# The head of an eight-core, two-layer attention and expert kernel: other queues, order and engines for the first transfers and splits

## The diff under test

Transfers: SyncE now issues x, the context, the context part of W, the key/value part, the query part; then it waits for rope, rows and mask, and issues the output part of W and five small tables. ScalarE issues identity, vectors, rope, rows and mask. `rope` and `mask` move from `RP` to `XS`. Splits: for group 0 ScalarE takes W hi (and `ident_r`, `mask_r`), VectorE takes W lo; for group 1 ScalarE takes W hi and GpSimd still W lo. VectorE clears its two tiles ahead of everything, and the rope tables of the keys (index 1) come before those of the queries. `late_consts` (q_ln to r0) moves from step 0 of group 0 to step 2 of the last group.

```diff
@@ -272,4 +272,4 @@
         SQB = (TV[:, 1, :], RP[:, 512:1024])
-        rope = RP[:, 0:512].rearrange("p (k t d) -> p k t d", k=2, t=TT)
-        mask = RP[:, 512:1024].rearrange("p (t n) -> p t n", t=TT)
+        rope = XS[:, 0:512].rearrange("p (k t d) -> p k t d", k=2, t=TT)
+        mask = XS[:, 512:1024].rearrange("p (t n) -> p t n", t=TT)
@@ -311,5 +311,6 @@
         first_kv_in, ctx_loaded, loaded = sem("first_kv_in"), sem("ctx_loaded"), sem("loaded")
+        first_ckv_in, rope_loaded, mask_loaded = sem("first_ckv_in"), sem("rope_loaded"), sem("mask_loaded")
         ctx_hi, ctx_lo, consts = sem("ctx_hi_ready"), sem("ctx_lo_ready"), sem("consts")
         own_copied, stored = sem("own_copied"), sem("stored")
-        LOADS, N_CONSTS, EARLY_CONSTS = 9, 18, 10
+        LOADS, N_CONSTS, EARLY_CONSTS = 5, 18, 10
         L0 = {n: sem(f"attn0_{n}") for n in ATTN0_SEMS}
@@ -378,12 +379,12 @@
             sp.dma_start(X[:, :, :], x_d).then_inc(x_loaded, 16)
-            sp.dma_start(vec[:, :], vec_d).then_inc(vec_loaded, 16)
-            sp.dma_start(W_raw[:, 0:Q0], wg_d[0, :, 0:Q0]).then_inc(first_kv_in, 16)
             sp.dma_start(ctx_raw[:, :, :], ctx_d).then_inc(ctx_loaded, 16)
-            sp.dma_start(ident[:, :], ident_d).then_inc(ident_loaded, 16)
+            sp.dma_start(W_raw[:, CKV0:KV0], wg_d[0, :, CKV0:KV0]).then_inc(first_ckv_in, 16)
+            sp.dma_start(W_raw[:, KV0:Q0], wg_d[0, :, KV0:Q0]).then_inc(first_kv_in, 16)
             sp.dma_start(W_raw[:, Q0:O0], wg_d[0, :, Q0:O0]).then_inc(L0["w_in"], 16)
-            for t, d in ((rows[:, :, :], rows_d), (rope[:, :, :, :], rope_d), (mask[:, :, :], mask_d),
-                         (r0_raw[:, :, :], router0_d), (r1[:, :, :], router1_d), (inv[:, :], inv_d),
+            sp.wait_ge(rope_loaded, 32)
+            sp.wait_ge(mask_loaded, 16)
+            sp.dma_start(W_raw[:, O0:GW], wg_d[0, :, O0:GW]).then_inc(L0["wo_in"], 16)
+            for t, d in ((r0_raw[:, :, :], router0_d), (r1[:, :, :], router1_d), (inv[:, :], inv_d),
                          (RS[:, 7, 0:E0], desc_d), (mu[:, :], mu_d)):
                 sp.dma_start(t, d).then_inc(loaded, 16)
-            sp.dma_start(W_raw[:, O0:GW], wg_d[0, :, O0:GW]).then_inc(L0["wo_in"], 16)
@@ -862,5 +863,3 @@
                 act.wait_ge(L0["raw"], n + 1)
-                if n == 1:
-                    act.wait_ge(consts, EARLY_CONSTS)
-                elif n >= 2:
+                if n >= 2:
                     act.wait_ge(L0["sums"], n - 1)
@@ -899,5 +898,26 @@
+            def w_hi0(g, part):
+
+                a, z = ((Q0, O0), (KV0, Q0), (CKV0, KV0))[part]
+                if g == 0 and part > 0:
+                    act.wait_ge((first_kv_in, first_ckv_in)[part - 1], 16)
+                else:
+                    act.wait_ge(L0["w_in"], 16 * (g + 1))
+                nc.scalar.activation(W.hi[:, a:z], W_raw[:, a:z], ACT.Copy).then_inc(L0["w_hi"], 1)
+
+            act.dma_start(ident[:, :], ident_d).then_inc(ident_loaded, 16)
+            act.dma_start(vec[:, :], vec_d).then_inc(vec_loaded, 16)
+            act.dma_start(rope[:, :, :, :], rope_d).then_inc(rope_loaded, 16)
+            act.dma_start(rows[:, :, :], rows_d).then_inc(rope_loaded, 16)
+            act.dma_start(mask[:, :, :], mask_d).then_inc(mask_loaded, 16)
+            act.wait_ge(ident_loaded, 16)
+            nc.scalar.activation(ident_r[:, :], ident[:, :], ACT.Copy).then_inc(consts, 1)
             act.wait_ge(ctx_loaded, 16)
             nc.scalar.activation(ctxT.hi[:, :, :], ctx_raw[:, :, :], ACT.Copy).then_inc(ctx_hi, 1)
+            w_hi0(0, 2)
             split_rows(norms[0])
+            w_hi0(0, 1)
+            w_hi0(0, 0)
+            act.wait_ge(mask_loaded, 16)
+            nc.scalar.activation(mask_r[:, :, :], mask[:, :, :], ACT.Copy).then_inc(consts, 1)
             act.wait_ge(vec_loaded, 16)
@@ -918,4 +938,7 @@
             t_vec0(0, 2)
+            w_hi0(1, 0)
             t_vec0(0, 0)
+            w_hi0(1, 1)
             t_vec0(0, 1)
+            w_hi0(1, 2)
             for g in range(GROUPS0):
@@ -1204,6 +1227,3 @@
                 a, z = ((Q0, O0), (KV0, Q0), (CKV0, KV0))[part]
-                if g == 0 and part > 0:
-                    dve.wait_ge(first_kv_in, 16)
-                else:
-                    dve.wait_ge(L0["w_in"], 16 * (g + 1))
+                dve.wait_ge(L0["w_in"], 16 * (g + 1))
                 nc.vector.tensor_copy(W.hi[:, a:z], W_raw[:, a:z]).then_inc(L0["w_hi"], 1)
@@ -1309,2 +1329,4 @@
             def late_consts():
+                dve.wait_ge(vec_loaded, 16)
+                dve.wait_ge(loaded, 16 * LOADS)
                 nc.vector.tensor_scalar(q_ln[:, 0:4], vec[:, V_QLN:V_QLN + 4], HEAD_SCALE, None, ALU.mult)\
@@ -1327,6 +1349,13 @@
+            def first_lo(part):
+
+                a, z = ((Q0, O0), (KV0, Q0), (CKV0, KV0))[part]
+                dve.wait_ge(L0["w_hi"], nth_split(0, part))
+                nc.vector.tensor_tensor(W.lo[:, a:z], W_raw[:, a:z], f32(W.hi[:, a:z]), ALU.subtract)\
+                    .then_inc(L0["w_lo"], 1)
+
+            nc.vector.memset(f32(PT.hi[:, :, KEY_TILES - 1, 0:P]), 0.0).then_inc(consts, 1)
+            nc.vector.memset(f32(PT.lo[:, :, KEY_TILES - 1, 0:P]), 0.0).then_inc(consts, 1)
             dve.wait_ge(x_loaded, 16)
             norm_rows(norms[0], X, XN)
-            split_part(0, 2)
-            split_part(0, 1)
             dve.wait_ge(ctx_hi, 1)
@@ -1334,13 +1363,8 @@
                 .then_inc(ctx_lo, 1)
+            first_lo(2)
             split_rows(norms[0])
-            split_part(0, 0)
-            dve.wait_ge(vec_loaded, 16)
-            dve.wait_ge(ident_loaded, 16)
-            dve.wait_ge(loaded, 16 * (LOADS - 1))
-            nc.vector.tensor_copy(ident_r[:, :], ident[:, :]).then_inc(consts, 1)
-            nc.vector.tensor_copy(mask_r[:, :, :], mask[:, :, :]).then_inc(consts, 1)
-
-            nc.vector.memset(f32(PT.hi[:, :, KEY_TILES - 1, 0:P]), 0.0).then_inc(consts, 1)
-            nc.vector.memset(f32(PT.lo[:, :, KEY_TILES - 1, 0:P]), 0.0).then_inc(consts, 1)
-            for j in range(2):
+            first_lo(1)
+            first_lo(0)
+            dve.wait_ge(rope_loaded, 32)
+            for j in (1, 0):
                 row = rows[:, j:j + 1, :]
@@ -1366,3 +1390,2 @@
             front0(0, 1)
-            split_part(1, 0)
             t_hi0(0, 0)
@@ -1370,4 +1393,2 @@
             back0(0, 1)
-            split_part(1, 1)
-            split_part(1, 2)
             def max0(g, u):
@@ -1405,2 +1426,3 @@
                         turned0_lo(0, 1)
+                    if (g, s) == (GROUPS0 - 1, 2):
                         late_consts()
@@ -1857,4 +1879,2 @@
             norm_rows(norms[0])
-            for part in (2, 1, 0):
-                split_part(0, part)
             projected0(0, 3)
```

## The program it belongs to

```python
x = x + L0_xattn(layernorm(x), ctx, wq, wk, wv, wo, wk_ctx, wv_ctx, q_norm_w, k_norm_w)
x = x + L0_ffn(layernorm(x), Wr, Win, Wout)          # 8 experts, top 2
x = x + L1_xattn(layernorm(x), ctx, ...)             # fp8 round trips, 8 groups
x = x + L1_ffn(layernorm(x), gate_w, ..., inv_map)   # 64 routes, 8 groups

def L0_xattn(x, h_ctx, ...):                         # 16 heads, 4 kv heads, head size 128
    q, k, v = x @ wq, x @ wk, x @ wv
    k_ctx, v_ctx = h_ctx @ wk_ctx, h_ctx @ wv_ctx    # 512 context rows, no rope
    q, k, k_ctx = rms_norm(q, q_w), rms_norm(k, k_w), rms_norm(k_ctx, k_w)
    q, k = q*cos + rotate_half(q)*sin, k*cos + rotate_half(k)*sin
    scores = q @ concat(k_ctx, k).T * scale + causal_mask
    return (softmax(scores) @ concat(v_ctx, v)) @ wo
```

## Where the time went without the edit

| | us |
|---|---|
| median of 3 runs | 418.68 |
| range | 417.98 to 427.79 |
| profiled execution | 419.47 |
| its span, slowest core (core 2) | 417.3 |
| spans of the 8 cores | 412.6 to 417.3 |
| granted TensorE clock, 8 cores | 0.91 to 0.92 |
| busy PE / DVE / ACT / POOL | 339.2 / 310.3 / 249.2 / 170.9 |

### One profiled run, no edit

The page is one execution under the profiler, slowest core; times in us unless marked ns, Lnnn a source line. Parts: engine busy times, 40 slices in busy tenths (PEclk is TensorE's granted clock), DMA queues, the critical chain, the costliest instruction groups (busy, mean ns, idle before and its releaser), DMA issues.

```text
span 417.3 us, 6678 instructions; the slowest of 8 cores (412.6 to 417.3 us)
## 1 busy us (share of the span) xinstructions
PE 339.2 (81%) x2274; PEld 295.8 (71%) x2274; DVE 310.3 (74%) x754; ACT 249.2 (60%) x475; POOL 170.9 (41%) x205
## 2 busy tenths in 40 slices
PE   0846795996998998987699996889999999862597
PEld 0724684986997897887599995567787778641375
DVE  2589999588788968663678967977889888714862
ACT  1332566765677777765368854666778676532363
POOL 2398687256536422002000002246566665613125
PEclk9975898899899999999599999699999999877589
DMA  7810201200004001002144544114442241305200
GB/s 202 268 45 1 102 2 50 102 0 2 2 0 152 1 2 52 0 2 101 20 166 132 214 146 165 29 71 153 152 150 76 91 167 62 119 1 197 102 2 6
DMA packets 8865, 34.50 MB, mean 83 GB/s; under 512 B 1472, under 2 KB 2048, under 8 KB 7424
## 3 DMA queue, kind: packets, MB, share of 16 engines
q1 hardware_dynamic: 8832, 34.08, 24.1%
HBM read 33.95 MB, written 0.07 MB: 81 GB/s over the span
## 4 chain that ended last, share of the span: by engine, by line
PE 48%; DVE 24%; issue 12%; POOL 5%; ACT 4%; DMA 4%; SPq 2%; DVEq 0%; POOLq 0%; ACTq 0%
PE PS L184 11%; PE PS L185 10%; PE PS L186 10%; PE PS L551 3%; PE PS L669 3%; PE PS L681 3%; DVE PT_lo L1301 2%; DVE KN L1278 2%; POOL rr L1816 2%; DMA mu<-in_mask_up 2%; DMA W_raw<-in_w_groups 2%; DVE MX L1377 2%; DVE KN L1288 2%; DVE KN L1277 1%; SPq L387 1%
## 5 line engine op out<-in xcount | busy, mean ns | idle before, releaser
L908 ACT ACTIVATE prob<-PS,NM,RQ 128x640 f32<-128x640 f32 (+1 forms) x32 | 30.0, 937 | 11.2 <-DVE NM L1380 11.0
L894 ACT ACTIVATE prob<-prob,RC 128x640 f32<-128x640 f32 (+1 forms) x32 | 28.2, 882 | 12.9 <-DVE RC L1296 12.8
L1816 POOL TENSOR_TENSOR rr<-vv,vec 128x2 f32<-128x2 f32 (+1 forms) x44 | 33.8, 769 | 3.4
L1558 DVE TENSOR_SCALAR KN<-KN,mv,rr 128x128 f32<-128x128 f32 (+1 forms) x64 | 31.8, 546 | 3.1 <-POOL rr L1816 3.0
L1301 DVE TENSOR_TENSOR PT_lo<-PS,PT_hi 128x640 fp32r<-128x640 f32 (+1 forms) x32 | 28.4, 887 | 7.2 <-ACT PT_hi L888 7.1
L1377 DVE TENSOR_REDUCE MX<-PS 128x1 f32<-128x640 f32 (+1 forms) x32 | 28.2, 882 | 4.9 <-PE PS L542 4.8
L551 PE MATMUL PS<-ident,prob 128*128 128x128 f32 x176 | 26.0, 285 | 7.0 <-DVE PT_lo L1301 7.0
L184 PE MATMUL PS<-W_hi,ctx_hi 128*128 128x256 f32 x96 | 29.5, 307 | 2.1 <-DVE ctx_lo L1333 1.2
L184 PE MATMUL PS<-PT_hi,V_hi 128*128 128x256 f32 x96 | 29.7, 309 | 1.4 <-DVE PT_lo L1301 1.3
L1799 POOL TENSOR_SCALAR ln_v<-mv 128x2 f32<-128x2 f32 (+1 forms) x4 | 0.8, 190 | 71.2 <-DVE mv L1187 71.2
L184 PE MATMUL PS<-W_hi,QT_hi 128*128 128x256 f32 (+2 forms) x96 | 29.1, 303 | 0.3 <-DVE QT_lo L1765 0.3
(11 more groups left out here) (270 smaller groups left out, 1222.4 us busy)
## 6 DMA issues: line engine op xcount, KB each, us to landing
W_raw<-in_w_experts SPq DMA_DIRECT2D x8, 1024.0 KB, 5.7
W_raw<-in_w_groups SPq DMA_DIRECT2D x14, 512.0 KB, 6.4
W_raw<-in_w_groups SPq DMA_DIRECT2D x8, 768.0 KB, 5.5
W_raw<-in_w_groups SPq DMA_DIRECT2D x3, 1024.0 KB, 6.0
W_raw<-in_w_experts SPq DMA_DIRECT2D x5, 608.0 KB, 5.3
W_raw<-in_w_groups SPq DMA_DIRECT2D x8, 256.0 KB, 5.6
XS<-in_w_experts SPq DMA_DIRECT2D x2, 608.0 KB, 4.0
V<-in_w_experts SPq DMA_DIRECT2D x1, 608.0 KB, 4.9
```

What stands on the lines that cost most here:

```text
L894: nc.scalar.activation(p, p, ACT.Copy, scale=RC[:, u % 4, 0:1]).then_inc(L0["pnorm"], 1)
L908: nc.scalar.activation(probs[t][:, 0:w], PS[:, base:base + w], ACT.Exp, bias=NM[:, u % 4, 0:1], scale=RQ[:, col:col + 1], accum_out=SM[:, ...
L1558: last = nc.vector.tensor_scalar(kn[:, m, :], raw[:, m, :], mv[0:rows_, n % 2, m, 0:1], rr[0:rows_, n % 2, m:m + 1], ALU.subtract, ALU.mult)
L1816: nc.gpsimd.tensor_tensor(root, vv[0:rows_, n % 2, 0:blocks], minus_half[0:rows_, :].broadcast_to([rows_, blocks]), ALU.pow).then_inc(L["r ...
```

## On the chip

Run time went down by 0.92%.

The changed kernel takes 414.49 us (median of 4 runs, 414.11 to 415.34), the kernel before 418.46 us beside it. The ratio is 0.9908, interval 0.9883 to 0.9933: 0.9% faster, which is (1 - 0.9908) x 418.46 = 3.9 us, with 2.8 to 4.9 by the interval. Some runs of any of these kernels take about 10 us more (of the kernel before one in four, 427.79 us), and all ratios, intervals and averages here leave them out. The profiled execution took 415.34 us; its slowest core is core 4, with a span of 413.6 us against 417.3.

A forecast was written before the change was run, and what follows sets the result against it. Where the change acts, VectorE's instruction order and one late transfer were taken to set the pace, not TensorE. Terms: 4.5 + 1.5 + 1.5 - 1 + 0.5 = 7 us; 418.7 - 7 = 411.7 us, range 408.0 to 415.5.

The forecast's parts named there:

- the head: Start of the kernel up to the first sum of squares: 4.5 us sooner, carried unchanged through VectorE's chain to first scores.
- The first sum of squares: VectorE holds ctx_lo, three W lo and the tables by about 15.2 us, so this start, 19.73 us before, gains 4.5.
- The wait for the small tables goes: VectorE's 3.85 us wait ahead of building the rope tables disappears, as part of the 4.5 us gain.
- The first projection: Context split near 7.5 us instead of 9.69; with group 0's W lo on VectorE, the start gains 1.6 us, no more.
- W hi off VectorE: 2.92 us leaves the path between scores and row maximum; about 1.5 us shows, since the maximum then waits for scores.
- The late constants: 2.3 us of VectorE work leaves the second unit: 1.5 us gained there, about 1 us charged in the last group.
- The clock: Some TensorE work falls at the higher clock, for about half a microsecond.
- The way to a slower end: ScalarE's group 1 W hi waits 4 us ahead of query transposes, plus 2.3 us of constants in last group: 417.5 us.

The follow-up runs named there:

- the new head alone: Changed kernel with late constants and group 1's W hi back on VectorE; new transfers, queues, group 0's splits and narrow waits stay: 0.9984 against the kernel before.

## Afterwards

### Why the prediction was right in direction and too high in size

The forecast was 7 us, 411.7 in a range of 408.0 to 415.5; measured were 3.9 us and 414.49, inside the range near its slow end. The main cause of the measured 3.9 us is work that left VectorE between the first query batches and the second row maximum: the W hi casts of group 1, which went to an idle ScalarE, and the late constants, which went to the last group. With both put back and the whole new head kept, the kernel gained 0.7 us (ratio 0.9984, interval 0.9965 to 1.0003); 3.2 of the 3.9 us were gone. By the span of the median core, averaged over the runs, they are 2.4 of 3.4 us (410.76 to 413.20, with 414.14 before). The forecast had it the other way round: 4.5 of its 7 us were to come from the head.

- **The first sum of squares was to come 4.5 us sooner; this is the step that failed.** Median over the cores it came 1.2 us sooner (18.19 to 17.01), slowest core against slowest core 2.0. Three things were wrong in it. The base was the slowest core's row, 19.73 us; the median core was 1.5 us ahead of it, so that part was never there to gain. That VectorE would be done with the splits and the tables by 15.2 us left out when the query part of W arrives: at 14.03 us on the slowest core, so that VectorE idled 1.58 us and finished its tables at 17.7 us. With the tables ahead of that split the first sum came at 15.56 us. And the shift was to carry through unchanged, which held only for the small one (with the new head alone 1.7 us at the first sum, 1.7 at the fourth, 1.8 at the 301st matmul). Of the further 1.5 us that the tables ahead of the split gave the first sum, 1.0 us reached the last matmul, since the second sum then waited 1.39 us for TensorE's second batch.
- **"The wait for the small tables goes" was right, and worth less than its 3.85 us.** In the kernel before, with VectorE waiting only for the three tables that it needs, the wait ended early and the kernel gained nothing (0.9998): VectorE's next cast took 2.33 us instead of 0.23, beside a subtraction of 2.37 us on GpSimd. With that cast and the mask's on ScalarE and the two clears first, the first rope product took 2.22 us, and the kernel gained 1.7 us (0.9960); by the median core 1.0 us, as much as the whole new head alone.
- **The first projection was to start 1.6 us sooner** and starts 0.8 us sooner (median of the cores, 12.24 to 11.42). The context came as expected, with its split at 7.65 us in the median against 7.5 forecast, but the vectors, moved behind the identity in ScalarE's queue, landed at 7.2 to 8.7 us, where before they landed at 3.8 (2.6 us after their issue at 1.17). The normalised x waited for them and stood ahead of the context's lo part on VectorE. With all transfers put back in the old order the first projection started at 13.20 us, later than in the kernel before, and the kernel still gained 3.3 us (0.9921): the start of the first projection is not where the gain comes from. The Trainium skill's page "DMA: Bandwidth & Descriptors", section "Issuing engines are not separate DMA queues", says that transfers started by different engines interleave on the same DMA engines, and that a second queue saves only the time of issuing. The 0.5 us between the two arrangements doesn't speak against it, but they differ in the order of the transfers as well, so no run here tests the second queue alone.
- **W hi off VectorE was counted as 1.5 us.** Putting it back in the kernel that already had the constants back cost 2.1 us by the times, 1.0 us by the median core, and in the traces 1.9 us at the first row maximum and 0.6 to 1.0 us behind it: the right size. It was on the path. The two casts took 2.92 us, and without them the first row maximum had to wait 1.26 us for the scores, which leaves about 1.7 of the 2.92.
- **The late constants were counted as 1.5 us gained and 1 us paid later.** The gain was there (net 1.1 us by the times, 1.5 by the median core, 1.8 to 2.1 by the traces), but nothing was paid: TensorE's lead stayed at 4.2 us from the 500th to the 1000th matmul, with the moved constants at 162 us in between. They took 2.4 us in group 0 and 1.4 us in the last group. The charge that did not come makes up for a part of the missing head, which is luck.
- **The clock was counted as 0.5 us.** The granted clock from 30 to 46 us rose from 0.62 to 0.85 of 2.4 GHz on the slowest core (by the median of the cores 0.67 to 0.79), and a 512-column product at 36 us starts every 0.24 us, where before one at 39 us started every 0.43. It is inside the points above and was not measured by itself.
- **The way to a slower end, ScalarE's W hi of group 1 waiting for its transfer ahead of the query copies, happened and cost next to nothing.** On the slowest core ScalarE waited 2.45 us, until 28.19, and was done at 29.25; the transposes that the next copy reads ended at 28.21 + 1.11 = 29.32. On two of the other cores W hi ended after the transposes, by 0.2 and 0.3 us. The row of the slowest core:

```profile
28.19 1.06 ACT L906 ACTIVATE W_hi<-W_raw 128x1024 fp32r<-128x1024 f32 x1 [2.45 <-DMA W_raw<-in_w_groups]
```

What stays open: how the 3.2 us divide between W hi and constants (2.1 and 1.1 by the times, 1.0 and 1.5 by the median core, 0.6 and 1.8 by the traces), what the new order of the transfers is worth (0.5 us by the times, 0.2 by the median core), and whether the tables in front of the split, 1.1 us faster by the median core, would show in the time of the slowest core (0.9925 against 0.9908).

### What to carry to other kernels

On a chain where one engine runs without a gap, moving its work to an idle engine, or to a later stage with slack, can be worth more than bringing inputs sooner, as here (3.2 against 0.7 us); look for what that engine does between the last input and the first consumer. When an engine's wait is cut, read its next instructions against what the other engines do at that time: the wait may only change its name. Read a shift from the median core as well as from the slowest: here the slowest core's first sum of squares was 1.5 us behind the median core's, and a third of the forecast 4.5 us came from that. The median core's span, averaged over runs, also tells kernels apart where the slowest core's time doesn't.

### What the runs showed of the hardware

A VectorE instruction that starts while GpSimd runs a long subtraction can be held until that one ends. With the kernel before's wait for the tables shortened, a 128x128 cast took 2.33 us instead of 0.23, and with that cast gone a 128x256 product took 2.22 us instead of 0.36; they ended 0.1 and 0.3 us after GpSimd's 2.37 us instruction. The two W hi casts that this change moved take 2.92 us in the kernel before, where they began at 35.14 beside GpSimd's W lo:

```profile
34.66 2.78 POOL L1808 TENSOR_TENSOR W_lo<-W_raw,W_hi 128x1024 fp32r<-128x1024 f32 x1
```

Two casts of the same size take 0.76 us at 8.04 us, where they began ahead of it. Not every instruction is held: in the changed kernel the row maximum, which reads PSUM, starts at 34.06 us on the slowest core, while GpSimd's first W lo of that group (32.24 to 35.02) runs, and takes 0.82 us; at 161.33 us, with GpSimd idle, the same takes 0.81.

This agrees with the Trainium skill's page "SBUF — State Buffer", section "Who interferes with whom": the two engines share one pair of ports, the one that issues first has it for its whole instruction, and an instruction of VectorE is caught if it runs in a two-port mode or reads two inputs from SBUF. Which mode the casts ran in no run here shows.

The same W lo of 1,024 columns takes 1.23 us on VectorE and 2.37 us on GpSimd.
